# Two weight tiles beside x, the third tile's masks ahead of the last piece of x, and block transposes alternating with mask sums

### What does this kernel compute?

```python
def layer0(x, weight, mask, weight_packed, scale, zero_point, bias):
    # x: (2, 4096, 4096) float32; weight, mask: (4096, 4096); packed: two 4-bit values in each int32
    block_mask = mask.reshape(128, 32, 128, 32).sum(axis=(1, 3)) > 0
    w_masked = weight * repeat_blocks(block_mask)          # 32 x 32 blocks
    x = layernorm(x + einsum('bsk,nk->bsn', x, w_masked))
    w = (unpack_4bit(weight_packed) - zero_point) * scale
    return layernorm(x + einsum('bsi,oi->bso', x, w) + bias)
```

### What does the change do?

Weight tiles 0 and 1 (`NV0` = 2) are now loaded in eighths beside the pieces of x, and TensorE runs 16 matmuls for each piece where it ran 8. Their four masks stand at the head of the load order. The two masks of tile 2 are loaded and summed ahead of the last piece of x, and the weights of tile 2 come in four loads of 0.5 MB where the other tiles have two of 1 MB. VectorE's order behind x changes: block transposes and mask sums alternate one by one, and the first evictions are put among them, in the order half 0 of tiles 0 to 3, then half 1 of tiles 0 to 3. PSUM banks, squares and statistics follow that order, and mask sums of later tiles stand elsewhere in the loop. The host lays the weights out for the new loads. The bytes loaded in all are the same.

```diff
--- before.py
+++ after.py
@@ -20,7 +20,7 @@
     assert D == 4096 and SC == 1024
     C = 32
     HW = 512
-    NV0 = 1
+    NV0 = 2
     NCG = 8
     NCH = 8
 
@@ -29,7 +29,8 @@
 
     t_xk = nc.dram_tensor("xk", [NCG, 128, 4 * SC], F32, kind="ExternalInput")
     t_w0 = nc.dram_tensor("w0", [NCG, 128, 512 * NV0], F32, kind="ExternalInput")
-    t_w1 = nc.dram_tensor("w1", [C - NV0, 2, 128, 2048], F32, kind="ExternalInput")
+    t_w2 = nc.dram_tensor("w2", [4, 128, 1024], F32, kind="ExternalInput")
+    t_w1 = nc.dram_tensor("w1", [C - NV0 - 1, 2, 128, 2048], F32, kind="ExternalInput")
     t_mk = nc.dram_tensor("mk", [C, 2, 128, 2048], I32, kind="ExternalInput")
     t_pk = nc.dram_tensor("pk", [NCH, 8, 64, 2048], I32, kind="ExternalInput")
     t_szb = nc.dram_tensor("szb", [NCH, 3 * HW], F32, kind="ExternalInput")
@@ -153,8 +154,17 @@
 
         vh = sorted(((v, h) for v in range(C) for h in range(2)), key=lambda a: idx(*a))
 
+        ev = [(v, 0) for v in range(4)] + [(v, 1) for v in range(4)] + vh[8:]
+        ev_at = {a: k for k, a in enumerate(ev)}
+        NWC = NCG + 4 + 2 * (C - NV0 - 1)
+
         def bank1(v, h):
-            return (2 * v + h) % 8
+            if v < 4:
+                return 2 * v + h
+            return (0, 2, 4, 6, 1, 3, 5, 7)[idx(v, h) % 8]
+
+        def wchunk(v, j):
+            return NCG + j if v == NV0 else NCG + 4 + 2 * (v - NV0 - 1) + j
 
         BANK2 = (2, 4, 6, 1, 5, 7, 0, 3)
 
@@ -225,10 +235,14 @@
                             in_=t_w0.ap()[g]).then_inc(q_w[g % 3], 16)
 
             def load_w(v, j):
-                i = NCG + 2 * (v - NV0) + j
+                i = wchunk(v, j)
                 e.wait_ge(s_wf, i - 2)
-                e.dma_start(out=f32_at(RB_WR + 8192 * (i % 3), 2048),
-                            in_=t_w1.ap()[v - NV0, j]).then_inc(q_w[i % 3], 16)
+                if v == NV0:
+                    e.dma_start(out=f32_at(RB_WR + 8192 * (i % 3), 1024),
+                                in_=t_w2.ap()[j]).then_inc(q_w[i % 3], 16)
+                else:
+                    e.dma_start(out=f32_at(RB_WR + 8192 * (i % 3), 2048),
+                                in_=t_w1.ap()[v - NV0 - 1, j]).then_inc(q_w[i % 3], 16)
 
             def load_rows(n):
                 if n < 2:
@@ -260,9 +274,14 @@
             for i in range(2 * NV0):
                 load_mask(i)
             for g in range(NCG):
+                if g == NCG - 1:
+                    load_mask(2 * NV0)
+                    load_mask(2 * NV0 + 1)
                 load_x(g)
                 load_w0(g)
-            for v in range(NV0, C):
+            for j in range(4):
+                load_w(NV0, j)
+            for v in range(NV0 + 1, C):
                 load_mask(2 * v)
                 load_mask(2 * v + 1)
                 load_w(v, 0)
@@ -295,16 +314,16 @@
             e.memset(acc[:, 0: 2 * SC], 0.0).then_inc(s_az, 1)
             e.wait_ge(s_az, 1)
 
-            def add_stats(i):
-                v, h = vh[i]
-                e.wait_ge(s_ev, i + 1)
+            def add_stats(k):
+                v, h = ev[k]
+                e.wait_ge(s_ev, k + 1)
                 if v > 0:
-                    e.wait_ge(s_as, idx(v - 1, h) + 1)
+                    e.wait_ge(s_as, ev_at[v - 1, h] + 1)
                 e.tensor_tensor(acc_s(h), acc_s(h), ht(h, v), ALU.add).then_inc(s_as, 1)
-                e.wait_ge(s_sq, i + 1)
+                e.wait_ge(s_sq, k + 1)
                 if v > 0:
-                    e.wait_ge(s_aq, idx(v - 1, h) + 1)
-                e.tensor_tensor(acc_q(h), acc_q(h), sqb(i), ALU.add).then_inc(s_aq, 1)
+                    e.wait_ge(s_aq, ev_at[v - 1, h] + 1)
+                e.tensor_tensor(acc_q(h), acc_q(h), sqb(k), ALU.add).then_inc(s_aq, 1)
 
             def add_centered(h, v):
                 e.wait_ge(s_cen, C * h + v + 1)
@@ -356,9 +375,9 @@
                 pat = [[C * HW, 128], [1, 64], [HW // 2, C]]
                 e.transpose(bass.AP(h_i, o, pat), bass.AP(x_i, o, pat)).then_inc(s_rt, 1)
 
-            def evict(i):
-                v, h = vh[i]
-                e.wait_ge(s_g1, i + 1)
+            def evict(k):
+                v, h = ev[k]
+                e.wait_ge(s_g1, idx(v, h) + 1)
                 e.wait_ge(s_rt, 4 * h + 4)
                 e.tensor_tensor(ht(h, v), ps[bank1(v, h)][:, 0:HW], ht(h, v),
                                 ALU.add).then_inc(s_ev, 1)
@@ -466,40 +485,43 @@
             for i in range(2 * NV0):
                 reduce_mask(i)
             for g in range(NCG):
+                if g == NCG - 1:
+                    reduce_mask(4)
+                    reduce_mask(5)
                 cast_x(g)
             regroup_x(0, 0)
-            reduce_mask(2)
-            reduce_mask(3)
             regroup_x(0, 1)
+            reduce_mask(6)
             regroup_x(0, 2)
-            reduce_mask(4)
-            reduce_mask(5)
+            reduce_mask(7)
             regroup_x(0, 3)
+            reduce_mask(8)
+            evict(0)
+            evict(1)
+            reduce_mask(9)
             regroup_x(1, 0)
-            reduce_mask(6)
-            reduce_mask(7)
-            evict(0)
+            evict(2)
             regroup_x(1, 1)
-            reduce_mask(8)
-            reduce_mask(9)
+            reduce_mask(10)
             regroup_x(1, 2)
+            reduce_mask(11)
+            evict(3)
             regroup_x(1, 3)
-            evict(1)
-            reduce_mask(10)
-            reduce_mask(11)
-            evict(2)
-            evict(3)
-            evict(4)
-            evict(5)
-            for u in range(1, C - 4):
-                if u > 2:
-                    evict(2 * u)
-                if u + 5 < C:
-                    reduce_mask(2 * (u + 5))
-                if u > 2:
-                    evict(2 * u + 1)
-                if u + 5 < C:
-                    reduce_mask(2 * (u + 5) + 1)
+            for k in range(4, 8):
+                evict(k)
+            reduce_mask(12)
+            reduce_mask(13)
+            for u in range(4, C - 4):
+                v = u + 3 if u < 10 else u + 4
+                evict(2 * u)
+                if u == 10:
+                    reduce_mask(2 * v - 2)
+                    reduce_mask(2 * v - 1)
+                if v < C:
+                    reduce_mask(2 * v)
+                evict(2 * u + 1)
+                if v < C:
+                    reduce_mask(2 * v + 1)
             e.wait_ge(q_sh, 16)
             evict(56)
             evict(57)
@@ -605,19 +627,20 @@
                 if v >= 4:
                     e.wait_ge(s_g1, 2 * (v - 4) + 2)
                 e.wait_ge(s_bm, 2 * v + 2)
-                for j in range(2):
-                    w = NCG + 2 * (v - NV0) + j
+                nc_ = 8 if v == NV0 else 16
+                for j in range(C // nc_):
+                    w = wchunk(v, j)
                     e.wait_ge(q_w[w % 3], 16 * (w // 3 + 1))
                     for b in range(4):
-                        src = f32_at(RB_WR + 8192 * (w % 3) + 2048 * b, 512
+                        src = f32_at(RB_WR + 8192 * (w % 3) + 128 * nc_ * b, 32 * nc_
                                      ).rearrange("p (c n) -> p c n", n=32)
-                        dst = bass.AP(ring_bf, 4096 * (v % 4) + 2048 * j + 32 * b,
-                                      [[40960, 128], [128, 16], [1, 32]])
+                        dst = bass.AP(ring_bf, 4096 * (v % 4) + 128 * nc_ * j + 32 * b,
+                                      [[40960, 128], [128, nc_], [1, 32]])
                         i = e.mul(dst, src, bm[:, 4 * v + b: 4 * v + b + 1])
                     i.then_inc(s_wf, 1)
 
             def square(i):
-                v, h = vh[i]
+                v, h = ev[i]
                 e.wait_ge(s_ev, i + 1)
                 if i >= 2:
                     e.wait_ge(s_aq, i - 1)
@@ -637,7 +660,7 @@
                 i = 8 * n + k
                 e.wait_ge(s_un, i + 1)
                 if n == 0:
-                    e.wait_ge(s_wf, NCG + 2 * (C - NV0))
+                    e.wait_ge(s_wf, NWC)
                     if k >= 6:
                         e.wait_ge(s_g1, 61)
                 elif k < 7:
@@ -664,17 +687,21 @@
             e.wait_ge(s_cst, 5)
             for cg in range(NCG):
                 mask_w0(cg)
-            for v in range(NV0, 5):
+            for v in range(NV0, 6):
                 mask_w(v)
-            for u in range(C - 5):
+            square(0)
+            square(1)
+            square(2)
+            mask_w(6)
+            for k in range(3, 8):
+                square(k)
+            mask_w(7)
+            for u in range(4, C - 4):
                 square(2 * u)
                 square(2 * u + 1)
-                if u + 5 < C:
-                    mask_w(u + 5)
+                mask_w(u + 4)
             for i in range(3):
                 load_packed(i)
-            square(54)
-            square(55)
             square(56)
             square(57)
             cast(0, 0)
```

(16 more changed lines are left out.)

### What does the profiler show before the change?

The page is one execution under the profiler, slowest core; times in us unless marked ns, Lnnn a source line. Parts: engine busy times, 40 slices in busy tenths (PEclk is TensorE's granted clock), DMA queues, the critical chain, the costliest instruction groups (busy, mean ns, idle before and its releaser), DMA issues.

```text
span 999.6 us, 12988 instructions; the slowest of 8 cores (995.9 to 999.6 us)
## 1 busy us (share of the span) xinstructions
PE 910.2 (91%) x4148; PEld 410.6 (41%) x4148; DVE 591.1 (59%) x718; ACT 405.8 (41%) x572; POOL 257.9 (26%) x203
## 2 busy tenths in 40 slices
PE   1456999999999999999999998999999999999990
PEld 0112444444444444444444444444444444444440
DVE  2349964454455545543588984766657464758553
ACT  1214454554545454444520332515143333425375
POOL 0000033333333333334598991000000000010000
PEclk9777999999999999999999997999999999999995
DMA  9999999999999999996632651948466573826377
GB/s 274 337 329 333 335 333 333 339 342 331 338 330 335 341 334 333 334 342 210 214 124 85 201 173 37 280 114 259 141 214 194 150 237 107 285 69 214 121 301 319
DMA packets 53812, 250.43 MB, mean 251 GB/s; under 512 B 7920, under 2 KB 24304, under 8 KB 26352
## 3 DMA queue, kind: packets, MB, share of 16 engines
q1 hardware_dynamic: 44528, 182.48, 54.8%
q10 hardware_dynamic: 9216, 67.11, 21.0%
HBM read 224.40 MB, written 16.78 MB: 241 GB/s over the span
## 4 chain that ended last, share of the span: by engine, by line
PE 76%; DMA 7%; POOL 5%; issue 4%; ACT 3%; DVE 3%; SPq 1%; POOLq 0%; DVEq 0%; ACTq 0%
PE ps L732 43%; PE ps L772 32%; POOL xbuf L316 5%; DMA ring<-w 4%; DMA hbuf<-xk 3%; ACT ring L726 1%; SPq L252 1%; DVE hbuf L379 1%; ACT ring L661 1%; DMA acc<-szb 1%; DVE bmr L340 0%; PE ps L755 0%; ACT ring L601 0%; ACT nv L710 0%; DVE xbuf L351 0%
## 5 line engine op out<-in xcount | busy, mean ns | idle before, releaser
L732 PE MATMUL ps<-xbuf,ring 128*128 128x512 bf16 x2048 | 457.4, 387 | 57.0 <-ACT ring L601 26.2
L772 PE MATMUL ps<-ring,hbuf 128*128 128x512 bf16 x2048 | 445.9, 381 | 2.0 <-DVE hbuf L379 2.0
L732 PEld LDWEIGHTS ps<-xbuf,ring 128*128 128x128 bf16 x2048 | 202.5, 99 | 311.2 <-issue 78.3
L772 PEld LDWEIGHTS ps<-ring,hbuf 128*128 128x128 bf16 x2048 | 201.2, 98 | 245.6 <-issue 6.9
L340 DVE TENSOR_REDUCE bmr<-ring 128x2 f32<-128x2048 int32 x64 | 146.0, 2281 | 164.7 <-DMA ring<-mk 164.3
L616 ACT ACTIVATE ring<-ring,bm 128x512 bf16<-128x512 f32 x248 | 158.0, 710 | 119.7 <-DMA ring<-w 79.3
L647 ACT CAST ring<-ring 128x2048 bf16<-128x2048 int32 x64 | 121.3, 1898 | 150.9 <-PE ps L772 96.6
L370 DVE TENSOR_SCALAR ring<-ring,shs 128x2048 int32<-128x2048 int32 x64 | 90.3, 1417 | 109.2 <-DMA ring<-pk 109.2
L303 POOL TENSOR_TENSOR acc<-acc,hbuf 128x512 f32<-128x512 f32 x64 | 76.5, 1196 | 197.2 <-DVE hbuf L363 197.2
L307 POOL TENSOR_TENSOR acc<-acc 128x512 f32<-128x512 f32 x64 | 83.2, 1300 | 149.3 <-ACT acc L624 147.6
L320 POOL TENSOR_TENSOR acc<-acc 128x512 f32<-128x512 f32 x8 | 12.6, 1576 | 324.2 <-DMA acc<-szb 324.2
(11 more groups left out here) (37 smaller groups left out, 131.3 us busy)
## 6 DMA issues: line engine op xcount, KB each, us to landing
ring<-mk SPq DMA_DIRECT2D x64, 1024.0 KB, 14.0
ring<-pk ACTq DMA_DIRECT2D x64, 1024.0 KB, 7.2
ring<-w SPq DMA_DIRECT2D x62, 1024.0 KB, 13.6
hbuf<-xk SPq DMA_DIRECT2D x8, 2048.0 KB, 25.9
out<-ring SPq DMA_DIRECT2D x16, 1024.0 KB, 4.5
xbuf<-ring SPq DMA_DIRECT2D x256, 32.0 KB, 2.7
acc<-szb SPq DMA_DIRECT2D x8, 768.0 KB, 5.2
ring<-w SPq DMA_DIRECT2D x8, 256.0 KB, 20.1
```

The costliest lines, as they stand in the source:

```text
L732: i = e.matmul(ps[bank1(v, h)][:, 0:HW], wm_w(v, c), xt(h, c), start=(c == 0), stop=(c == C - 1), skip_group_check=True)
L772: i = e.matmul(ps[BANK2[j]][:, 0:HW], h_tok(h, v, j % 4), slab(v), start=(v == 0), stop=(v == C - 1), skip_group_check=True)
```

### How long did it take before?

| | value |
|---|---|
| median of 3 runs | 1000.07 us (999.7 to 1000.29) |
| profiled execution, its own time | 1001.2 us |
| span of its slowest core | 999.6 us (all cores: 995.9 to 999.6) |
| TensorE busy (PE) | 910.2 us, 91% of the span |
| VectorE busy (DVE) | 591.1 us, 59% |
| ScalarE busy (ACT) | 405.8 us, 41% |
| GpSimd busy (POOL) | 257.9 us, 26% |
| data read from HBM | 224.40 MB |

### What was predicted before the run?

DMA sets the pace until x's last piece lands, then TensorE runs without a gap. A gain of 2.6 us is given back by about 2.4 us of stalls: no real change, 999.6 us, range 996.5 to 1003.

### Did it help?

The kernel needs nearly the same time, 0.26% more.

The change made the kernel slower: 1002.07 us median (13 runs) against 999.8 us (13 runs of the kernel before beside them), a ratio of 1.0026 with a 95% interval of 1.0019 to 1.0034.

A forecast was written before the change was run, and what follows sets the result against it.

The forecast's parts named there:

- a gain of 2.6 us: First product on TensorE: its computed end moves from 509.9 us before to 507.3 us after.
- 2.4 us of stalls of TensorE: Ahead of tile 5: VectorE's chain has it ready near 140.4 us, TensorE wants it at 138; gives the gain back.
- The last cast of x: End of x's landing: 6.0 MB added ahead, about 18.1 us, moves it from 69.1 to about 87.2 us.
- The last 16 matmuls that run beside x: Last weight eighths masked near 91.3 us; matmuls begin at low clock, about 5.5 us, so tile 2 could start near 97.
- The gain from having tile 1 done by then: Behind x, tile 1's 13.7 us of matmuls and the 8.53 us wait for its mask sums are removed.
- the 997.4 that the prediction gave: Whole kernel: about 997.4 us if stalls are smaller than forecast and the gain stands.
- The two ends of the first product: TensorE: before, 83.8 + 2.1 + 424 = 509.9 us; after, 97 + 60 half tiles (410) = 507.3 us.
- some 2 us: VectorE's wait for mask 6, between the last cast's end and tile 5's masks, beside 46 us of work.
- the strongest way to a slower result: SyncE's in-order waits idle DMA some 3 us and shift VectorE's chain: about 1003 us; slower overall had chance 0.26.

### Why was the prediction wrong?

The prediction was no real change, 999.6 us, from a gain of 2.6 us less 2.4 us of stalls of TensorE, which was to find the masks of tile 5 late. (Taken from the 1000.07 us that it started from, these two terms give 999.9.) The kernel became 2.3 us slower: 1002.07 us against 999.8.

**The main cause.** The change puts a wait into SyncE's list of loads at a moment when nothing else keeps the DMA engines busy. The weights of tile 2 come in four small loads. SyncE can issue the third only when ScalarE has masked the weights of the last x piece, near 90 us, and the fourth only when it has masked the first quarter of tile 2, near 92 us. SyncE waits for each in order, and the two mask loads of tile 3 (masks 6 and 7), whose buffers are free by then, stand behind them. The share of time in which the DMA engines are busy falls to 0.52 to 0.65 from 85 to 95 us, and VectorE waits 2.3 to 5.9 us for mask 6. With that one mask load moved ahead of the waiting weight load, and nothing else altered, the share was 0.84 to 0.95, VectorE did not wait for mask 6, and the kernel took 997.71 us, which is 0.9982 (0.9968 to 0.9995) of the kernel before, where the change is 1.0026 (1.0019 to 1.0034) of it. The Trainium skill, page "DMA: Bandwidth & Descriptors", section "Anatomy of one DMA — SWDGE (gpsimd) path", says that a semaphore wait happens on the issuing sequencer before dispatch and not in the DMA engines. The section describes loads that GpSimd issues; here SyncE issues them, and the trace agrees, as the mask load was issued at 92.41 us when it stood behind the waiting loads and at 77.29 us when it stood ahead of them.

**What was right in the sum.** The last cast of x was forecast at 87.2 us and comes at 85.2 to 87.0. The last 16 matmuls that run beside x start at 89.1 to 91.4 us, forecast near 91.3. The gain from having tile 1 done by then is real: once mask 6 came earlier, the first product ended at 514.3 us on average instead of the 517.7 us before, and the kernel took 997.71 us, near the 997.4 that the prediction gave for a gain that is not eaten by stalls. The two ends of the first product that the prediction computed, 509.9 us before and 507.3 after, are both too early: before, on the core that it was worked out for, the product ended at 516.8. Only their difference enters the forecast.

**The term that was mis-sized.** The prediction allowed VectorE "some 2 us" of waiting for mask 6, and 2.4 us of stalls in all, ahead of tile 5. VectorE's wait was 2.3 to 5.9 us. TensorE's stall came ahead of tile 3 and was 1.28 to 4.36 us, 3.2 us on average. The figure of 2 us assumed that the DMA engines lose little time while SyncE waits. That SyncE, waiting in order, would leave them idle for some 3 us stood in the prediction as the strongest way to a slower result, at about 1003 us, with the wait for tile 2's small loads as one of its two causes. That is what happened, with 3.5 to 4.8 us idle; the prediction had left it out of its sum. The load list and the windows of the kernel before pointed to it: at 329 GB/s the 1.6 MB that is issued behind the last x piece and ahead of the waits lasts under 5 us (an estimate), and mask 6 was issued some 6 us after that piece had landed (92.41 against 86.33 us on core 2).

**The term that was left out.** The prediction gave a stall of TensorE only its own length. On six of the eight cores it cost more. These are the windows of core 1, with a stall of 3.79 us that ends at 115.60, and then of core 0, with one of 1.28 us that ends at 111.63; the third column from the right is the granted clock:

```profile
115.00:120.00 5.00, 4.40 (x11) 1.61 (x12) 4.89 (x5) 2.91 (x5) 0.00 (x0) 0.50 1.03 349
...
110.00:115.00 5.00, 3.67 (x17) 1.59 (x17) 5.00 (x2) 3.94 (x7) 0.00 (x0) 1.00 0.99 329
115.00:120.00 5.00, 5.00 (x25) 2.25 (x23) 4.65 (x7) 0.41 (x1) 1.16 (x1) 1.00 1.03 347
```

Core 1 runs 115 to 120 us at 0.50, the 1.2 GHz level, and core 0 at 1.00, 2.4 GHz. From the start of tile 3 to the end of the first product, later stalls taken off, the two cores that kept the clock (0 and 7) need 403.5 to 403.6 us (516.1 - 111.63 - 0.88 on core 0), and the six whose clock fell 405.1 to 406.3, so 1.5 to 2.7 us more. The time at the low clock bears that out. These are the low stretches of core 1 and of core 3 (its stall ends at 112.63):

```profile
114.50:121.50 7.00, 5.90 (x15) 2.11 (x16) 6.89 (x6) 3.41 (x6) 1.16 (x1) 0.51 0.99 335
...
112.75:116.25 3.50, 3.50 (x9) 1.21 (x8) 3.40 (x2) 2.19 (x4) 0.00 (x0) 0.51 1.03 325
```

Behind its stall core 1 is at half speed for 5.9 us, which by estimate costs 3.0 us, and it needed 2.6 us more than the two; core 3 is at half speed for some 3.6 us, which costs 1.8, and it needed 1.5 more. The two cores that kept the clock are the ones that end early, at 516.1 and 515.9 us, while core 1 ends at 521.8. On the average of the eight cores the account nearly closes, as an estimate: the gain before any stall was 4.2 us (the 3.4 measured with mask 6 loaded earlier and the 0.8 that TensorE still waited ahead of tile 5 there), not 2.6; stalls took 3.4 and the low clock 1.6, so the first product should end 0.8 us later than before, and it ends 1.0 later. The slowest core ends 3.2 us later. That the gain was larger than forecast was luck that hid part of the loss. The Trainium skill, page "TensorE: Matmul & The Clock Gate", section "HAM oscillation — how this bites in real kernels", says that waits for data between bursts of matmuls can drop the clock so that the next burst starts at the low one; core 1's windows above agree, and core 0's show that not every wait does it.

**What did not matter.** The alternation of transposes and mask sums on VectorE is not the fault. With the sums of masks 6 and 7 put side by side the stall moved from tile 3 (at most 1.22 us there) to tile 5 (3.0 to 4.0 us), and the kernel took 1003.44 us. VectorE has no slack between the last cast and tile 5's masks: even where it did not wait for mask 6, TensorE waited up to 1.55 us for tile 5. So its wait at the start was paid in both orders. Nor was it that x lands 17 us later: with mask 6 loaded earlier x landed just as late and the kernel was faster than before. With tile 2's masks loaded behind x the last cast came some 6 us earlier, and still the kernel took 1003.11 us, because the gap in the loads came back behind another wait.

**What stays open.** The clock's part is read from the spread of the cores and was not taken apart by a run of its own. It is also open why one stall of 2.79 us left the clock at 1.00 (core 7) and one of 2.30 us did not (core 3); with the two sums side by side even one of 3.78 us left it there (core 4).

### What carries over to other kernels?

In an issue list that is worked off in order, a load is as late as the latest wait ahead of it. When a change adds loads with waits of their own, write down what is in flight while each wait lasts, and put a load whose buffer is already free in front. Where an engine has a chain of work without slack, do not expect a new order further down to absorb a wait at its head; and where the slowest core sets the time, size a stall by the cores that have it worst.

### What did the runs show of the hardware?

A stall of TensorE of 1.28 us left the granted clock at 1.00 afterwards; one of 3.79 us was followed by 5.9 us at the 1.2 GHz level. On the six cores whose clock fell, behind stalls of 2.30 to 4.36 us, the matmuls up to the end of the first product took 1.5 to 2.7 us longer than on the two whose clock stayed. The length of a stall alone did not decide it, since the clock stayed behind one of 3.78 us in another run. The cores, which run the same program, differed by up to 3.9 us in when the sum of mask 6 began (99.2 to 103.1 us), more than in the last cast of x (85.2 to 87.0 us), and the stalls ahead of tile 3 spread from 1.28 to 4.36 us with it.
